# Causal attention in array halves, and one pipeline from its output to the expert routing

## What was changed

In attention, heads 0 and 1 of a group lie in rows 0 to 63 of the tiles, heads 2 and 3 in rows 64 to 127; each score product uses 64 rows, and products that follow one another mostly lie in opposite halves. The mask on the plain scores is two products of 64 rows; that on the shifted scores goes, and GpSimd clears the triangle in the exponentials. The shifted scores have three banks instead of two, the weighted sums one instead of two. Attention output, layer norm and routing become one stage, `hand_over`, over eight chunks, in which every engine does its steps for several chunks in each round; the splitting of the routing weights moves from VectorE to GpSimd. In the feed-forward the last product of a chunk and the addition come one unit into the next chunk.

```diff
-FULL = P - 3
+RG = 2
+ROWS = P // RG
+FULL = ROWS - 3
...
-        causal_attention(nc, dram, g)
-        layer_norm(nc, g, "n1", 0, CB, SB)
-        experts(nc, dram, g)
+        first_layer(nc, dram, g)
...
-    return [(h, qt, k0, min((qt + 1) * P - k0, CH)) for h in range(G0)
-            for qt in range(c * TPC, (c + 1) * TPC) for k0 in range(0, (qt + 1) * P, CH)]
+    NP = G0 // RG
+    of = [[(r * NP + p, qt, k0, min((qt + 1) * P - k0, CH)) for qt in range(c * TPC, (c + 1) * TPC)
+           for k0 in range(0, (qt + 1) * P, CH) for p in range(NP)] for r in range(RG)]
+    return [u for n in range(0, len(of[0]), NP) for r in reversed(range(RG)) for u in of[r][n:n + NP]]
...
-        q_rows = [sb(f"q{i}", [P, 2, G0, CH], BF) for i in range(2)]
-        k_rows = [sb(f"k{i}", [P, G0, S], BF) for i in range(2)]
+        NP = G0 // RG
+        q_rows = [sb(f"q{i}", [P, 2, NP, CH], BF) for i in range(2)]
+        k_rows = [sb(f"k{i}", [P, NP, S], BF) for i in range(2)]
         values = [sb(f"v{i}", [P, TPB, G0, 32]) for i in range(2)]
-        above = sb("above", [P, P], BF)
-        below = sb("below", [P, P], BF)
-        mask32 = [sb(f"mask32{i}", [P, P]) for i in range(2)]
+        pick = sb("pick", [P, 2, P], BF)
+        above = sb("above", [P, 2, P], BF)
...
-        SENT = 3 * 16
-        LOADED = (len(QRUNS) + len(KRUNS)) * 16
+        SENT = 3 * RG * 16
+        LOADED = RG * (len(QRUNS) + len(KRUNS)) * 16
+        row_half = lambda h: slice(h // NP * ROWS, (h // NP + 1) * ROWS)
+        row_group = lambda h: slice(h // NP * ROWS, h // NP * ROWS + FULL)
...
-        BANK_S1, BANK_S2, BANK_PV, BANK_T = 0, SCORES, SCORES + 2, SCORES + 4
+        RING = 3
+        BANK_S1, BANK_S2, BANK_PV, BANK_T = 0, SCORES, SCORES + RING, SCORES + RING + 1
         later = lambda it: not isinstance(it, int) or it > 0
+        diagonal = lambda c, kt: c * TPC <= kt < (c + 1) * TPC
+        NDIAG = 2 * TPC
...
-                        row = 0
-                        for first, n in runs:
-                            rows = slice(row, row + n * HD0)
-                            dst = k_rows[side][rows, :, part * CH:(part + 1) * CH] if op else q_rows[side][rows, part, :, :]
-                            sp.dma_start(dst, src[first * HD0:(first + n) * HD0, bass.ds(grp * G0, G0),
-                                                  bass.ds(b * S + part * CH, CH)]).then_inc(rows_loaded[side][part], 16)
-                            row += n * HD0
+                        for r in range(RG):
+                            row = r * ROWS
+                            for first, n in runs:
+                                rows = slice(row, row + n * HD0)
+                                dst = k_rows[side][rows, :, part * CH:(part + 1) * CH] if op else q_rows[side][rows, part, :, :]
+                                sp.dma_start(dst, src[first * HD0:(first + n) * HD0, bass.ds(grp * G0 + r * NP, NP),
+                                                      bass.ds(b * S + part * CH, CH)]).then_inc(rows_loaded[side][part], 16)
+                                row += n * HD0
...
                 def send_max(it, side, c):
                     sp.wait_ge(nmT_step, 10 * it + 5 * c + 5)
                     for k in range(3):
-                        row = q_rows[side][FULL + k:FULL + k + 1, c, :, :]
-                        sp.dma_start(row.rearrange("o h (t q) -> o (h t) q", q=P), max_part[c][:, k, :]).then_inc(max_sent, 16)
+                        for r in range(RG):
+                            row = q_rows[side][r * ROWS + FULL + k:r * ROWS + FULL + k + 1, c, :, :]
+                            sp.dma_start(row.rearrange("o h (t q) -> o (h t) q", q=P),
+                                         max_part[c][r * NP * TPC:(r + 1) * NP * TPC, k, :]).then_inc(max_sent, 16)
...
+                def clear(it, c, kt):
+                    pool.wait_ge(p_ready, it * NU + BASE[c] + (kt + 1) * G0 + RING)
+                    pool.sem_inc(pool_past, 1)
+                    lo = kt * P - c * CH
+                    block = probs[pv_of(c, kt) % 3][:, :, lo:lo + P]
+                    nc.gpsimd.affine_select(out=block, in_=block, compare_op=ALU.is_ge, fill=0.0, base=0,
+                                            pattern=[[0, G0], [1, P]], channel_multiplier=-1).then_inc(cleared, 1)
...
                 def body(it, side, follow):
+                    clear(it, 0, 0)
                     cut(it, 1)
                     if follow and later(it):
                         pool.wait_ge(pv_done, NPV * it)
                         pool.sem_inc(pool_past, 1)
                         fill(it + 1, 1 - side)
+                    for kt in range(1, TPC):
+                        clear(it, 0, kt)
                     if follow:
                         cut(it + 1, 0)
+                    for kt in range(TPC, TPB):
+                        clear(it, 1, kt)
...
                     bank = BANK_S1 + u % SCORES
                     diag = k0 + n == (qt + 1) * P
-                    last = nc.tensor.matmul(ps[:, bank, 0:n], q_rows[side][0:FULL, c, h, (qt % TPC) * P:(qt % TPC + 1) * P],
-                                            k_rows[side][0:FULL, h, k0:k0 + n], start=True, stop=not diag)
+                    last = nc.tensor.matmul(ps[:, bank, 0:n], q_rows[side][row_group(h), c, h % NP, (qt % TPC) * P:(qt % TPC + 1) * P],
+                                            k_rows[side][row_group(h), h % NP, k0:k0 + n], start=True, stop=not diag)
                     if diag:
-                        last = nc.tensor.matmul(ps[:, bank, n - P:n], g["ident_bf"][:, :], above[:, :],
-                                                start=False, stop=True)
+                        for half in range(2):
+                            last = nc.tensor.matmul(ps[:, bank, n - P:n], pick[row_half(h), half, :], above[row_half(h), half, :],
+                                                    start=False, stop=half == 1)
                     last.then_inc(s1_ready, 1)
...
                 def shifted_score(it, side, c, kt, h, u):
                     pe.wait_ge(p_ready, it * NU + u + 1)
-                    bank = BANK_S2 + u % 2
+                    bank = BANK_S2 + u % RING
                     q0 = max(c * CH, kt * P)
                     n = (c + 1) * CH - q0
-                    diag = q0 == kt * P
-                    last = nc.tensor.matmul(ps[:, bank, 0:n], k_rows[side][:, h, kt * P:(kt + 1) * P],
-                                            q_rows[side][:, c, h, q0 - c * CH:CH], start=True, stop=not diag)
-                    if diag:
-                        last = nc.tensor.matmul(ps[:, bank, 0:P], g["ident_bf"][:, :], below[:, :],
-                                                start=False, stop=True)
-                    last.then_inc(s2_ready, 1)
+                    nc.tensor.matmul(ps[:, bank, 0:n], k_rows[side][row_half(h), h % NP, kt * P:(kt + 1) * P],
+                                     q_rows[side][row_half(h), c, h % NP, q0 - c * CH:CH],
+                                     start=True, stop=True).then_inc(s2_ready, 1)
                 def weigh(it, side, c, kt):
-                    pe.wait_ge(p_ready, it * NU + BASE[c] + (kt + 1) * G0 + 2)
+                    pe.wait_ge(p_ready, it * NU + BASE[c] + (kt + 1) * G0 + RING)
+                    if diagonal(c, kt):
+                        pe.wait_ge(cleared, NDIAG * it + kt + 1)
...
-                        last = nc.tensor.matmul(ps[32 * h:32 * h + 32, BANK_PV + c, lo:CH], values[side][:, kt, h, :],
+                        last = nc.tensor.matmul(ps[32 * h:32 * h + 32, BANK_PV, lo:CH], values[side][:, kt, h, :],
                                                 probs[pv_of(c, kt) % 3][:, h, lo:CH], start=(kt == 0),
...
+def hand_over(nc, dram, g, o_tok, weights_T, exact_T, select):
...
+        def rounds(stages):
+            for i in range(NCH + 6):
+                for behind, stage in stages:
+                    if 0 <= i - behind < NCH:
+                        stage(i - behind)
...
+                rounds(((0, turn), (1, map_out), (2, turn_back), (3, turn_x), (4, logits), (6, turn_routes)))
...
+                rounds(((0, copy), (1, gate), (5, affinity), (3, high), (6, keep_routes), (3, keep)))
...
+                def cut(c):
+                    to = spread[c % 2]
+                    src, at = to[:, :, 3 * NE:P], NSPLIT * c
+                    pool.wait_ge(weighted, c + 1)
+                    for k in range(3):
+                        nc.gpsimd.tensor_copy(part[k][:, :, :], src).then_inc(split, 1)
+                        pool.wait_ge(split, at + 1)
+                        nc.gpsimd.tensor_copy(to[:, :, k * NE:(k + 1) * NE], part[k][:, :, :]).then_inc(split, 1)
+                        pool.wait_ge(split, at + 2)
+                        at += 2
+                        if k < 2:
+                            nc.gpsimd.tensor_tensor(rest[k][:, :, :], src, part[k][:, :, :], ALU.subtract).then_inc(split, 1)
```

(197 more changed lines are left out.)

222 lines of the change are left out of this document (106 added, 116 removed).

## The computation

```python
# block 0: causal attention, 16 heads of width 8, scale 8 ** -0.5
q = gelu(rope(x @ wqr + bqr)); k = gelu(rope(x @ wkr + bkr))
v = gelu(x @ wkv + bkv) @ wv + bv
x = x + gate * (softmax(causal(q @ k.T * scale)) @ v @ wo + bo)
# then 32 experts, 8 chosen per token by sigmoid(h @ Wr + br), and shared ones
# block 1: selective scan (state space), then a local transformer of 2 layers:
h = shift(x); h = layer_norm(h) * lg + lb
a, g = split(h @ w1 + b1); x = x + (a * gelu(g)) @ w2 + b2   # feed-forward
```

## Baseline

| What | Value |
|---|---|
| time, median of 3 | 2774.62 us (2774.18 to 2774.71) |
| profiled execution | 2775.54 us, its span 2773.7 us |
| TensorE busy | 2342.2 us, 84% of the span |
| VectorE busy | 1917.1 us, 69% |
| ScalarE busy | 1361.5 us, 49% |
| GpSimd busy | 985.9 us, 36% |
| plain scores on TensorE (L659) | 768 products, 252.9 us |
| shifted scores on TensorE (L678) | 720 recorded, 234.9 us |
| mask products (L662, L681) | 512 each, 113.6 and 111.5 us |

### One profiled run, no edit

How to read it: one execution, slowest core, us unless ns; L and a number is a source line. 1 busy time by engine, 2 the same in 40 slices (tenths; PEclk the granted TensorE clock), 3 DMA queues, 4 the chain that set the end, 5 groups by cost and what they waited for, 6 DMA issues and landing times. The chain is left out here.

```text
span 2773.7 us, 45526 instructions
## 1 busy us (share of the span) xinstructions
PE 2342.2 (84%) x14122; PEld 1151.3 (42%) x14170; DVE 1917.1 (69%) x2952; ACT 1361.5 (49%) x2909; POOL 985.9 (36%) x847
## 2 busy tenths in 40 slices
PE   7499999998579999986777777867999797999877
PEld 3134444443433434432223223234666543666643
DVE  6777777774444444468898989977888535888733
ACT  4266666666332222236555544544666423666622
POOL 4311111110200000035666666656666324666521
PEclk9699999999689999989899999988999998999999
DMA  4300000000000000000000000010111000111101
GB/s 155 88 15 25 24 24 25 23 24 7 12 0 0 0 0 0 0 0 0 0 0 1 0 0 0 1 65 20 28 29 32 20 0 8 32 29 28 29 3 31
DMA packets 45031, 54.20 MB, mean 20 GB/s; under 512 B 8400, under 2 KB 36048, under 8 KB 44496
## 3 DMA queue, kind: packets, MB, share of 16 engines
q1 hardware_dynamic: 44880, 52.26, 7.0%
HBM read 25.63 MB, written 9.44 MB: 13 GB/s over the span
## 5 line engine op out<-in xcount | busy, mean ns | idle before, releaser
L828 DVE TENSOR_REDUCE at_pm<-ps 128x1 f32<-128x512 f32 (+3 forms) x768 | 392.2, 554 | 126.6 <-PE ps L659 79.7
L795 ACT ACTIVATE at_p<-ps 128x512 f32<-128x512 f32 (+3 forms) x768 | 350.9, 489 | 193.2 <-PE ps L681 146.1
L1556 POOL TENSOR_TENSOR sc_seen<-hT 128x1024 f32<-128x1024 f32 x128 | 301.1, 2352 | 184.6 <-DVE hT L1612 154.4
L1612 DVE TENSOR_TENSOR_SCAN hT<-sc_decay,ps 128x1024 f32<-128x1024 f32 x128 | 292.7, 2287 | 18.9 <-ACT sc_decay L1520 12.3
L1457 PE MATMUL ps<-sc_seen,ident 128*128 128x512 f32 x512 | 261.5, 635 | 37.4 <-POOL sc_seen L1556 27.8
L659 PE MATMUL ps<-at_k,at_q 125*128 125x512 bf16 (+3 forms) x768 | 252.9, 333 | 42.2 <-DMA at_k<-qk_parts 34.7
L678 PE MATMUL ps<-at_q,at_k 128*128 128x512 bf16 (+3 forms) x720 | 234.9, 328 | 17.2 <-ACT at_p L795 6.6
L1156 ACT ACTIVATE mi_gate<-ps,w_odd 128x512 f32<-128x512 f32 (+1 forms) x136 | 93.8, 689 | 312.7 <-PE ps L1105 296.4
L1525 ACT ACTIVATE hT<-ps 128x1024 f32<-128x1024 f32 x128 | 131.2, 1025 | 218.1 <-POOL sc_seen L1556 129.7
L1933 ACT ACTIVATE la_p<-ps,la_nm 128x128 f32<-128x128 f32 x512 | 182.5, 382 | 112.4 <-DVE la_nm L1991 112.4
L1181 DVE SCALAR_TENSOR_TENSOR mi_up<-ps,w_odd,mi_gate 128x512 f32<-128x512 f32 x128 | 96.1, 751 | 177.8 <-ACT mi_gate L1156 177.8
(11 more groups left out here) (295 smaller groups left out, 4924.2 us busy)
## 6 DMA issues: line engine op xcount, KB each, us to landing
la_vs<-la_v SPq DMA_DIRECT2D x128, 128.0 KB, 2.3
qk_parts<-pj_piece SPq DMA_DIRECT2D x56, 128.0 KB, 2.4
w_odd<-in_w_l1f SPq DMA_DIRECT2D x1, 4361.0 KB, 13.0
at_k<-qk_parts SPq DMA_DIRECT2D x32, 128.0 KB
w_odd<-in_w_l0f SPq DMA_DIRECT2D x1, 3313.5 KB, 16.1
at_q<-qk_parts SPq DMA_DIRECT2D x32, 96.0 KB
resid<-in_x SPq DMA_DIRECT2D x4, 512.0 KB, 7.3
at_q<-qk_parts SPq DMA_DIRECT2D x32, 64.0 KB
```

The costliest lines, as they stand in the source:

```text
L795: nc.scalar.activation(probs[pv_of(c, kt) % 3][:, h, lo:CH], ps[:, BANK_S2 + u % 2, 0:CH - lo], ACT.Exp, scale=HD0 ** -0.5).then_inc(p_rea ...
L828: nc.vector.tensor_reduce(part_max[side][:, c, h * TPC + qt % TPC, k0 // CH:k0 // CH + 1], ps[:, BANK_S1 + u % SCORES, 0:n], axis=AX.X, op ...
L1556: nc.gpsimd.tensor_tensor(seen[n % 2][:, :], state[n % 2], c_rows[n % 2], ALU.mult).then_inc(weighed, 1)
L1612: nc.vector.tensor_tensor_scan(state[n % 2], decay[n % 2][:, :], flat(BANK_PUSH), 0.0, ALU.mult, ALU.add).then_inc(scanned, 1)
```

## A guess before measuring

TensorE was taken to bound attention, at 34.3 us for each of 16 iterations. Savings of 61 (attention), 4 (start), 30 (output to routing) and 9 (feed-forward) sum to 104 us, giving 2671 us, range 2610 to 2730.

## On the chip

Run time went up by 1.8%.

The changed kernel takes 2824.39 us (median of 4 runs, 2821.93 to 2829.2) against 2774.66 us of the kernel before: ratio 1.0181, 95% interval 1.0163 to 1.0198. It is slower by 50 us, where 104 us less was forecast.

A forecast was written before the change was run, and what follows sets the result against it.

The forecast's parts named there:

- the time of an iteration: Attention: 30.5 us an iteration instead of 34.3; 16 times 3.8 saves about 61 us.
- the short first half: Attention iteration: its first half, some 10.5 us, will wait for the row maxima sent by DMA and shrink little.
- overlap puts TensorE under VectorE: Attention: score products in alternating array halves mostly overlap, bringing TensorE's 34.3 us an iteration under VectorE, whose maxima need 24.5.
- Output to routing as one pipeline: Output, normalisation and routing, 98 us, should take about 68 in one pipeline of eight chunks: 30 us saved.
- The feed-forward: It loses most of the 13.9 us that TensorE waited before its last product: 9 us saved.
- The start: Halved memsets at the start save some 4 us.
- The clearing on GpSimd: Attention: GpSimd's clearing hides behind the next key tile.
- The way to the other side: Attention: halves do not overlap, doubled first mask costs some 27 us, waits 3 us an iteration: about 2800 us; slower: 0.04.

## Afterwards

### Why the prediction was wrong

**The main cause: the number of DMAs on one queue.** The changed kernel was forecast at 2671 us, 104 us faster, and is 50 us slower (2824.4 against 2774.7 us), because splitting the heads over two array halves turned ten loads and six sends an iteration into twenty and twelve, each with about as much issue time as the larger ones (0.67 us a load against 0.6). The row maxima, ready at 420.4 us in one iteration, stood behind ten loads until 424.7, and TensorE waited 3.6 us for them; over attention it waited 47.1 us for the maxima and 27.4 us for the next rows of k, after the start. Doing the same loads with eight long DMAs, all work kept, took 2737.3 us, below the old kernel's 2775.5, timed beside it; leaving the loads of the loop out took 2733.4 us; and the old kernel with nothing changed but its DMAs cut in two took 2890.6 us. Of the 153 us between forecast and measurement, eight loads in place of twenty give back 87. The other 66 us remain with the long loads: an iteration there is 3.1 us above the forecast (some 50 us in 16), the stage from attention's output to the routing gave 22 us less, and the feed-forward some 7 us more.

**The step that failed** is the time of an iteration: the prediction said that with twice the loads and sends on the queue the short first half, 10.5 us, would wait for the maxima and shrink little, and took 30.5 us an iteration. The mechanism was named, but not counted. In the old kernel the maxima were cut at 425.2 us and the last of the sends landed 3.2 us later, at 428.4, only 1.8 us before the product that needs them. In the changed kernel TensorE came to that product 6.0 us after the maxima were cut, at 426.35, and the way over the queue took 9.6 us, from 420.4 to 430.0: the loads in front took 4.1 us more and the sends 2.3 us more. What 9.6 is above 6.0 is the wait of 3.6 us. The first half, from one joining of the row maxima to the next, does not shrink a little, it grows, from 11.1 us (not 10.5) to some 15, and the late rows of k at the end of the second half were not foreseen at all. The iteration took 38.8 us, from 34.3.

The Trainium skill, in DMA: Bandwidth & Descriptors, section "Issuing engines are not separate DMA queues", says that the sequencer's time to initiate a DMA "is usually small relative to the DMA itself". For one DMA the trace agrees: a long load took 0.54 us to issue and 2.3 us from issue to landing. But the issues of one queue stand in a row, and ten loads occupied it for 7.3 us; here that sum decides.

**The clock was taken as fixed.** TensorE had 0.99 before and 0.82 after over attention. In one iteration it was almost idle for 4 us, waiting for the maxima, and then the granted clock was 0.50 for nine, while it was busy; the trace shows such a fall with each of twelve waits for DMA between 249 and 471 us. So these waits cost more than they lasted: TensorE was busy 476.7 us in steady attention at a mean clock of 0.84, and 454.0 us for nearly as many products with the eight long loads, whose clock there was 0.93. Not all of the fall goes with these waits, as neither that run nor the one without loads (0.97) comes back to 0.99.

**That overlap puts TensorE under VectorE was wrong too**, and independent of the queue. Products in opposite halves do start at the same instant. But with the loads in eight long DMAs, TensorE is still busy 454 of 510 us, VectorE 377, and an iteration is 33.6 us, not 30.5: only 0.7 us less than before the change. An order with neighbours in the same half took 14 us more (2751.7 against 2737.3), but many products still overlap in it, so what the overlap as a whole is worth was not measured. It touches only the scores and masks; the weighted sums took 176.4 us of TensorE with the long loads (163.4 before), and the mask products 134.2 us (113.6 and 111.5 before). Part of the saving went to waits, each under 17 us in total, for the copied sums, the exponentials, the clearing and the maxima, which stand in one order on one engine: TensorE was idle 56 of 510 us, and 20 of 530 before. That the three banks of scores, and the sums of all four heads between two key tiles, keep TensorE from running ahead is a guess that was not tested.

The Trainium skill, in TensorE: Matmul & The Clock Gate, section "Measured speedup vs the span model", gives 3.07 times for four row tiles of 32 rows. The trace agrees that tiles run at once, with two products of half the rows each both starting at 405.70 us. No such factor comes out for the stage, in which other work stands between them: its iteration is 33.6 us against 34.3.

**Mis-sized terms.** Output to routing as one pipeline was to save 30 us and saved 8.4 (95.2 to 86.8): its clock was 0.62 (0.68 before), and a round of all steps on one chunk each still took 8 to 9 us; what holds a round was not tested. The feed-forward was to save 9 and saved about 16: TensorE's wait before its last product fell from 13.9 to 1.4 us, and where the rest comes from was not tested. The start was right, 4.8 us for 4. The clearing on GpSimd was nearly hidden, as forecast: it held TensorE 4.7 us, and some 10 with the long loads.

**The way to the other side** was described as halves that do not overlap and a doubled mask that costs, with late maxima and the clearing only as an addition of 3 us an iteration, at about 2800 us and a chance of 0.04. The halves overlap, and the waits for DMA alone made 4.8 us an iteration (74.5 in 15.5): the forecast of a slower kernel had the sign and nearly the time, but mostly for the wrong reason.

### What to carry to other kernels

Before a tile is split, count the DMAs that the split adds to each queue, multiply by the issue time of one as the trace has it (0.54 to 0.67 us here, whatever the size), and put the sum on the timeline between the moment the data are ready and the moment they are needed. A small, urgent transfer behind bulk loads on one queue is a chain like any other: here 1.8 us of slack stood against some 6.4 us more on the queue. Sending the maxima ahead of the loads, or over another queue, was not tried. Overlap on an engine is worth only what that engine's whole order of work, with the products between, lets through.

### What was not expected of the hardware

- The issue time hardly follows the size: two loads of 48 rows in 1.08 us (0.54 each), six of 8 to 24 rows in 4.00 us (0.67 each).
- A wait of 3.6 us was followed by nine microseconds at half clock with TensorE busy in 8.5 of them; over attention the clock fell from 0.99 to 0.82 with almost the same busy time, 539 and 529 us.
- Cutting DMAs in two, with not a byte more moved, cost the old kernel 115 us, 4.1%.
